# Expert layer on one chip: second product in two parts, loads respaced, last division in halves, first loads reordered

### What is the reference?

```python
def _L0_attn_ref(hidden_states, Wq, bq, Wk, bk, Wv, bv, Wo, bo, ln_w, ln_b):
    x = layernorm(hidden_states) * ln_w + ln_b
    q, k, v = (x @ W + b for each).reshape(B, S, 16, 64)
    q, k = l2norm(q), l2norm(k)
    state = q
    for _ in range(2):
        att = softmax(einsum('bqhd,bkhd->bqhk', state, k))
        state = einsum('bqhk,bkhd->bqhd', att, v)
    return hidden_states + state.reshape(B, S, 1024) @ Wo + bo

def _L0_ffn_ref(x, norm_w, w1, w3, w2, gate_w, a1, b1, a3, b3, a2, b2):
    t = rmsnorm(x) * norm_w
    weights = top-2 of softmax(t @ gate_w.T), renormalised      # 8 experts
    h1 = (t @ w1.T) + 2 * (t @ a1.T) @ b1.T      # per expert, rank 16, F = 4096
    h3 = (t @ w3.T) + 2 * (t @ a3.T) @ b3.T
    act = silu(h1) * h3
    out_e = act @ w2.T + 2 * (act @ a2.T) @ b2.T
    return sum over experts of weights * out_e

xn = _layernorm(x)                                # x is (16, 2048, 1024)
s = _L0_attn_ref(xn, ...)
g = _silu(_L0_ffn_ref(xn, ...))
return x + s * g
```

### What was edited?

In the steps of the first sequence that carry work for the second sequence's tokens (`fl % 8` in 4 and 6), the second product is made in two parts, the first two of its four passes where it stood and the other two behind that work; VectorE's and ScalarE's taking up of its sum moves behind their work on the slice, and in all other steps VectorE's sum moves ahead of the finishing of tiles. SyncE's loads of tokens, routing and finishing inputs for a chunk wait until 12 slices of it are done. The last division of attention is made in two halves of 256 columns, the first ahead of an output tile and the second behind `select(0)`. The first loads are issued in another order with a semaphore of their own, and a silu of one column is put ahead of the expert stage.

```diff
+def next_tokens(b, fl):
+    return b + 1 < NB and fl < NQ * NF and fl % 8 in (4, 6)
 # SyncE, start
-                    if i == 0:
-                        for n, dst in enumerate((lnwbc, lnbbc, nwbc)):
-                            e.dma_start(out=dst, in_=rows_h[n, :].partition_broadcast(128)).then_inc(c_rows, 16)
+                    if i == 1:
+                        for n, dst in enumerate((lnwbc, lnbbc)):
+                            e.dma_start(out=dst, in_=rows_h[n, :].partition_broadcast(128)).then_inc(c_ln, 16)
                     if i == 2:
+                        e.dma_start(out=nwbc, in_=rows_h[2, :].partition_broadcast(128)).then_inc(c_rows, 16)
 # SyncE, expert stage
+            def put_out(i):
+                e.wait_ge(z_f, NT * b + i + 1)
+                e.dma_start(out=out_h[b, 128 * i:128 * (i + 1), :], in_=xf[i % 3]).then_inc(out_st[i % 3], 16)
             for i in range(NT):
                 tc = i // 4
-                if i >= 2:
-                    (store of tile i - 2)
+                if i % 4 == 0 and tc >= 1:
+                    put_out(i - 2)
+                    put_out(i - 1)
+                    e.wait_ge(h_act, 2 * (NFQ * b + NF * tc + 12))
+                    if tc + 1 < NQ:
+                        e.wait_ge(rr_s, NQ * b + tc)
+                        tokens_in(tc + 1)
+                        routing_in(tc + 1)
+                if i % 4 >= 2:
+                    put_out(i - 2)
                 e.dma_start(out=sf[i % 2], in_=ssp[b, i]).then_inc(sf_ld[i % 2], 16)
                 if i >= 3:
                     tile_out(e, b, i - 3)
                 e.dma_start(out=xf[i % 3], in_=x_h[b, 128 * i:128 * (i + 1), :]).then_inc(xf_ld[i % 3], 16)
-                if i % 4 == 3 and tc < 2:
-                    e.wait_ge(rr_s, NQ * b + tc + 1)
-                    tokens_in(tc + 2)
-                    routing_in(tc + 2)
 # TensorE: output projection's claims
-                if n % 8 == 0:
+                if n == LATE:
+                    e.wait_ge(a_half, 3 * (b + 1))
+                    e.wait_ge(a_fin, 2 * NU * (b + 1) - 1)
+                elif n % 8 == 0:
                     e.wait_ge(a_fin, 2 * NU * b + NU + NPAIR * (n // 8 + 1))
+                if n == LATE + 4:
+                    e.wait_ge(a_fin, 2 * NU * (b + 1))
 # TensorE, expert stage; second(wl, ks) is the old block with k in ks
+                split = next_tokens(b, fl)
                 if fl >= LAG:
+                    second(fl - LAG, range(2 if split else KG))
                 (adapters' difference of slice fl, L1017, as before)
-                    if b + 1 < NB:
-                        if fl % 8 == 4:
-                            transposes(b + 1, fl // 8)
-                        if fl % 8 == 6:
-                            logits(b + 1, fl // 8)
+                if split:
+                    if fl % 8 == 4:
+                        transposes(b + 1, fl // 8)
+                    else:
+                        logits(b + 1, fl // 8)
+                    if fl >= LAG:
+                        second(fl - LAG, range(2, KG))
 # ScalarE
+            e.activation(lnt[:, 0:1], gw[:, 0:1], AF.Silu)
             (in a split step the copy of a chunk's first sums goes behind silu[1])
 # VectorE, end of attention
             sums_out(1, NU - 1)
+            half_divided()              # columns 0 to 255: reciprocal, sum, product
             out_half(LATE - 1)
-            divided(1, NU - 1)
             select(0)
+            divided(1, NU - 1, slice(256, 512), rdl)
 # VectorE, expert stage, one step
                     e.tensor_tensor(act[0][fl % 2], silu[0], h3w[0], ALU.mult).then_inc(h_act, 1)
+                if not next_tokens(b, fl):
+                    sums_add(fl - LAG)
                 (finishing of tile fl - LAG - 1: L1554, L1557)
-                (the add of fl - LAG into outacc, L1564, in every step)
                 (h3w[1], act[1], comb: L1568, L1570)
+                    if next_tokens(b, fl):
+                        sums_add(fl - LAG)
```

More of the change, by code:

```diff
@@ L298, in build_program @@
     rden = r4(20480, 512, F32)
+    rdl = r4(0, 256, F32)
     second = rden
@@ L368, in sums_place @@
         return rot["J", b, j + 1] if j < 7 else rot["Q", b, j]
+    c_ln = sem("c_ln")
     c_rows = sem("c_rows")
@@ L410, in build_program @@
     a_fin = sem("a_fin")
+    a_half = sem("a_half")
     n_sq = sem("n_sq")
@@ L584, in sp_program @@
             e.wait_ge(d_mm, 2 * NT * (b + 1))
+            def put_out(i):
+                e.wait_ge(z_f, NT * b + i + 1)
+                e.dma_start(out=out_h[b, 128 * i:128 * (i + 1), :], in_=xf[i % 3]).then_inc(out_st[i % 3], 16)
             for i in range(NT):
                 tc = i // 4
-                if i >= 2:
-                    e.wait_ge(z_f, NT * b + i - 1)
-                    e.dma_start(out=out_h[b, 128 * (i - 2):128 * (i - 1), :], in_=xf[(i - 2) % 3]
-                                ).then_inc(out_st[(i - 2) % 3], 16)
+                if i % 4 == 0 and tc >= 1:
[8 more added lines that the diff above has]
+                    put_out(i - 2)
                 e.dma_start(out=sf[i % 2], in_=ssp[b, i]).then_inc(sf_ld[i % 2], 16)
@@ L594, in sp_program @@
                 e.dma_start(out=xf[i % 3], in_=x_h[b, 128 * i:128 * (i + 1), :]).then_inc(xf_ld[i % 3], 16)
-                if i % 4 == 3 and tc < 2:
-                    e.wait_ge(rr_s, NQ * b + tc + 1)
-                    tokens_in(tc + 2)
-                    routing_in(tc + 2)
-            for i in range(NT - 2, NT):
-                e.wait_ge(z_f, NT * b + i + 1)
-                e.dma_start(out=out_h[b, 128 * i:128 * (i + 1), :], in_=xf[i % 3]).then_inc(out_st[i % 3], 16)
+            put_out(NT - 2)
+            put_out(NT - 1)
         for n in range(3):
@@ L645, in pool_program @@
                 e.wait_ge(x_ld[0], 16)
-                e.wait_ge(c_rows, 48)
+                e.wait_ge(c_ln, 32)
                 for h in range(2):
@@ L654, in pool_program @@
                         e.wait_ge(t_mm, 2 * i - 2)
+                    if i == 0:
+                        e.wait_ge(c_rows, 16)
                     e.tensor_tensor(nx_buf(0, i), xt[0][i % 7], nwbc, ALU.mult).then_inc(l_nx, 1)
@@ L958, in pe_program, with second @@
                     low_rank_in(0)
+            def second(wl, ks):
+                g, tt = wl // KG, wl % KG
+                r = rot["O", b, wl]
+                last = g % 8 == 7
+                if ks[0] == 0:
+                    e.wait_ge(h_cmb, KG * (NFQ // KG * b + g + 1))
+                    e.wait_ge(w2_ld[g % 2], 16 * (NFQ // KG // 2 * b + g // 2 + 1))
+                    if last:
+                        e.wait_ge(rr_s, NQ * b + g // 8 + 1)
+                    take(e, r)
+                for k in ks:
+                    for h in range(2):
+                        mm = e.matmul(pair(r)[:, 512 * h:512 * (h + 1)],
+                                      comb[g % 2][:, 512 * k + 128 * tt:512 * k + 128 * (tt + 1)],
+                                      w2s[g % 2][:, D * k + 512 * h:D * k + 512 * (h + 1)],
+                                      start=(k == 0), stop=(k == KG - 1 and not last))
+                if ks[-1] == KG - 1:
+                    if last:
+                        for h in range(2):
+                            mm = e.matmul(pair(r)[:, 512 * h:512 * (h + 1)], rrs[:, 128 * tt:128 * (tt + 1)],
+                                          b2c[:, 512 * h:512 * (h + 1)], start=False, stop=True)
+                    mm.then_inc(o_mm, 1)
             for fl in range(NFQ + LAG):
@@ L1154, in act_program, with sums_begin @@
                     e.activation(v, v, AF.Exp, scale=-0.5).then_inc(l_rs, NT)
+            e.activation(lnt[:, 0:1], gw[:, 0:1], AF.Silu)
+            def sums_begin(wl):
+                ro = rot["O", b, wl]
+                e.wait_ge(o_mm, NFQ * b + wl + 1)
+                if wl == 0:
+                    late_stored(e, b)
+                if wl >= NF:
+                    e.wait_ge(z_f, NT * b + 4 * (wl // NF - 1) + wl % KG + 1)
+                e.activation(outacc[wl % KG], pair(ro), AF.Copy).then_inc(pair_free[ro[0]], 2)
             for fl in range(NFQ + LAG):
@@ L1164, in act_program @@
                 wl = fl - LAG
[L1165 to L1173, removed]
+                first_sums = 0 <= wl < NFQ and wl // KG % 8 == 0
+                if first_sums and not next_tokens(b, fl):
+                    sums_begin(wl)
                 if fl < NFQ:
@@ L1178, in act_program @@
                     e.activation(silu[1], pair(r)[:, 0:512], AF.Silu).then_inc(pair_free[r[0]], 1)
+                if first_sums and next_tokens(b, fl):
+                    sums_begin(wl)
                 if wl >= 0 and wl // KG % 8 == 7:
@@ L1242, in next_norm @@
                 if i == 0:
-                    e.wait_ge(c_rows, 96)
+                    e.wait_ge(c_ln, 64)
                 e.wait_ge(xn_ld[i % 2], 16 * (i // 2 + 1))
@@ L1253, in next_norm @@
```

(30 more changed lines are left out.)

### What did one profiled run look like?

One profiled execution on the slowest core, in us unless ns is written; L12 is line 12 of the kernel. 1 busy time (PEld: TensorE's weight loads), 2 busy tenths in 40 slices (PEclk: granted clock), 3 DMA queues, 4 the chain that ended last, 5 costly groups with the idle time before them and its releaser, 6 DMA issues.

```text
span 4399.0 us, 66561 instructions; the slowest of 8 cores (4371.2 to 4399.0 us)
## 1 busy us (share of the span) xinstructions
PE 4146.3 (94%) x19200; PEld 1618.0 (37%) x19200; DVE 2886.7 (66%) x4122; ACT 2602.0 (59%) x2952; POOL 633.2 (14%) x780
## 2 busy tenths in 40 slices
PE   5999999999998999899999999999999999999998
PEld 3322222333333444444443222223333344444443
DVE  7455555778885666667644555656777767666666
ACT  5799989999962222222227999899999621212121
POOL 3333322100001111111112222211000010000010
PEclk9999999999999999999999999999999999999999
DMA  6356822001235463745430000010002244646453
GB/s 164 46 72 77 97 25 53 15 25 54 84 109 154 139 203 133 209 144 186 134 119 8 11 6 11 1 39 1 25 30 68 94 157 141 194 135 195 134 188 124
DMA packets 108996, 418.33 MB, mean 95 GB/s; under 512 B 16048, under 2 KB 16048, under 8 KB 98608
## 3 DMA queue, kind: packets, MB, share of 16 engines
q0 software_dynamic: 62176, 287.68, 25.0%
q1 hardware_dynamic: 46480, 126.38, 9.7%
HBM read 418.04 MB, written 72.88 MB: 112 GB/s over the span
## 4 chain that ended last, share of the span: by engine, by line
PE 80%; ACT 7%; DVE 5%; issue 4%; DMA 3%; POOL 0%; DVEq 0%; ACTq 0%; SPq 0%; POOLq 0%
PE ps L971 19%; PE ps L863 18%; PE ps L848 10%; PE ps L1002 9%; PE ps L843 7%; ACT r L1125 7%; PE ps L787 4%; DMA r<-wfb 3%; PE ps L900 3%; PE ps L986 2%; PE ps L977 2%; PE ps L1017 2%; PE ps L775 1%; PE ps L795 1%; DVE r L1564 1%
## 5 line engine op out<-in xcount | busy, mean ns | idle before, releaser
L1125 ACT ACTIVATE r<-ps 128x1024 bf16<-128x1024 f32 x2048 | 1965.3, 1030 | 184.1 <-PE ps L863 91.8
L863 PE MATMUL ps<-r 128*128 128x512 bf16 x4096 | 1186.6, 382 | 12.1 <-DVE r L1384 11.4
L971 PE MATMUL ps<-r 128*128 128x512 bf16 x4096 | 936.1, 382 | 74.8 <-DVE r L1568 35.3
L1163 ACT ACTIVATE r<-ps 128x512 f32<-128x512 f32 x256 | 153.1, 598 | 831.4 <-PE ps L977 827.6
L848 PE MATMUL ps<-r 128*128 128x512 bf16 x2048 | 607.4, 378 | 22.2 <-ACT r L1125 19.2
L971 PEld LDWEIGHTS ps<-r 128*128 128x128 bf16 x4096 | 400.4, 98 | 563.6 <-issue 96.1
L863 PEld LDWEIGHTS ps<-r 128*128 128x128 bf16 x4096 | 339.7, 97 | 465.5 <-issue 186.4
L715 POOL DMA_DIRECT2D r<-wfb x256 | 135.2, 528 | 2438.6 <-PE ps L986 1541.5
L1002 PE MATMUL ps<-r 128*128 128x512 bf16 x2048 | 483.7, 379 | 1.6 <-DVE r L1539 1.6
L843 PE MATMUL ps<-r 64*128 64x512 bf16 x2048 | 400.9, 384 | 47.1 <-ACT r L1125 40.8
L1397 DVE RECIPROCAL r<-r 128x512 f32<-128x512 f32 x128 | 428.3, 3346 | 0.0
(11 more groups left out here) (140 smaller groups left out, 3771.8 us busy)
## 6 DMA issues: line engine op xcount, KB each, us to landing
r<-wfb POOLq DMA_DIRECT2D x256, 608.0 KB, 4.7
r<-w2b POOLq DMA_DIRECT2D x64, 1024.0 KB, 7.4
r<-x SPq DMA_DIRECT2D x88, 512.0 KB, 7.5
wfb<-wf POOLq DMA_DIRECT2D x32, 608.0 KB, 9.4
r<-ssp SPq DMA_DIRECT2D x32, 512.0 KB, 10.3
out<-r SPq DMA_DIRECT2D x32, 512.0 KB, 4.4
ssp<-r SPq DMA_DIRECT2D x24, 512.0 KB, 3.7
w2b<-w POOLq DMA_DIRECT2D x8, 1024.0 KB, 21.3
```

The costliest lines, as they stand in the source:

```text
L863: mm = e.matmul(acc[h], v[:, c, 64 * h:64 * h + 128], att[t % 4][:, 512 * h:512 * (h + 1)], start=(c == 0), stop=(c == NT - 1))
L971: e.matmul(pair(r)[:, 512 * br:512 * (br + 1)], w[:, D * br + 128 * c:D * br + 128 * (c + 1)], nx[n][:, :, c, :], start=(c == 0), stop=False)
L1125: e.activation(att[t % 4], pair(r), AF.Exp).then_inc(pair_free[r[0]], 2)
```

### How fast was the old version?

| | |
|---|---|
| time, median of 3 runs | 4410.86 us (4408.28 to 4925.49) |
| time of the profiled execution | 4400.59 us |
| span of its slowest core (7) | 4399.0 us (cores 4371.2 to 4399.0) |
| TensorE busy | 4146.3 us, 94% |
| VectorE, ScalarE, GpSimd busy | 66%, 59%, 14% |
| mean granted TensorE clock, core 7 | 0.992 |
| second product L1002 | 2048 matmuls, 483.7 us busy |
| weight slices, L715 | 256 loads of 608 KB, 4.7 us to landing (median) |
| reciprocals L1397 | 128 of 128x512, 3346 ns each |

### What happened to the run time?

Run time went down by 0.85%.

| | before | after |
|---|---|---|
| time, median | 4410.86 us | 4371.40 us (5 runs, 4367.45 to 4892.86) |
| ratio, 95% interval | | 0.9915 [0.9895, 0.9934] |
| profiled execution, its slowest core's span | 4400.59, 4399.0 us | 4371.71, 4370.1 us |
| mean of the eight cores' spans | 4389.4 us | 4351.2 us |
| mean granted TensorE clock of the cores | 0.9924 | 0.9935 |

The kernel is 0.85% faster by the ratio (the two medians differ by 39.5 us), which is "within 2%" as forecast and inside the range of 4322 to 4378 us; the sum of the prediction was 67 us. Executions in which one die ran at a clock of 0.84 (the 4892.86 us) are left out of the ratio.

The account below looks back on a forecast made before the run. TensorE, busy 94% of the span, was taken to bound the kernel, with its idle time to be won. Terms of 30 + 24 + 4 + 3 + 4 + 2 = 67 us off 4410.9 gave 4344 us, range 4322 to 4378.

Parts of the forecast that it names:

- within 2%: Outcome class for the whole kernel's time, changed by no more than 2% either way; given a chance of 0.85.
- The gap behind the inserted work: Behind inserted tiles of the first sequence, TensorE's 35.3 us wait for the bank VectorE reads nearly all closes: 30 us.
- The waits for weight slices: In the expert stages, moving half the other transfers to slice 12 takes away most of 34.8 us of waits: 24 us.
- The slower case that the prediction feared: Loads issued together at slice 12 hold up slices and low-rank product, 15 us per chunk: 4464 us; over 2% slower 0.03.
- The end of the kernel: In the last tiles, ScalarE's 1.07 us leaves a tile's period of 5.1 us, three times: 4 us.
- The other small terms: Last division's wait 4 us, first silu's wait 3 us, reordered first loads 2 us.
- The output projection's waits: At attention's last division, a wait of 7.7 us goes by about half: 4 us.
- The wait for the first silu: At the first silu, 4.1 us, mostly the function's switch, which a small early silu takes: 3 us.
- The first attention step: At the kernel's start, the reordered first loads were counted at 2 us.

### Why was the prediction right about the outcome and wrong about three of its steps?

The change made the kernel 39.5 us faster (4410.86 to 4371.40 us, ratio 0.9915 [0.9895, 0.9934]). The main cause is the closed gap behind each tile of the next sequence that is threaded into the first sequence's expert stage: TensorE's wait for the bank that VectorE still reads fell from 35.3 to 3.3 us. With the split of the second product and the late taking up of its sum both undone, and all else as changed, that wait is 38.3 us and the kernel is no faster than before (1.0007 [0.9985, 1.0029]).

- **The gap behind the inserted work, predicted at 30 us: right.** The prediction said that half of the second product, put behind the inserted tile, and the sum moved behind VectorE's read of the bank together close it. The wait fell by 32 us. With the late sum alone 16.2 us of it are left and the ratio is 0.9962, so the late sum does not do it alone; the half product alone was not run.
- **The waits for weight slices, "Moving half of them to slice 12 should take away most; I count 24 us": wrong, and the largest miss.** The waits for weight slices went from 27.4 to 25.9 us as the mean of the cores, and with the loads put back where they had been the kernel takes the same time (0.9904 [0.9875, 0.9933]). The prediction saw that a burst caused the waits, but not that the change sends out a burst of its own: tokens, routing and the finishing inputs of two tiles, nine transfers in 14 us, with a DMA share of 0.97 at 190 GB/s in a stretch of 8 us there. In chunks 1 and 2 of both sequences the waits only moved, from in front of slices 8 and 9 (counted from 0) to in front of slices 15 and 16. With these loads spread over the chunk (9, 12, 16, 20 and 24 slices) every such wait in chunks 1 to 3 is gone and the kernel takes 4337.8 us (0.9844 [0.9824, 0.9864]); with the routing's loads of chunks 2 and 3 cut to a sixteenth, so that most of the work on them is done with the routing of two chunks before, it takes 4337.9 us. By the Trainium skill, page "DMA: Bandwidth & Descriptors", section "Issuing engines are not separate DMA queues", transfers issued by different engines run on the same 16 DMA engines and interleave there. The trace agrees: the slices are issued by GpSimd, the burst by SyncE, and TensorE waited up to 10.1 us for a slice on the slowest core. The slower case that the prediction feared, 15 us more in each of six chunks, did not come: chunk 3 of either sequence has no such wait before or after.
- **Left out: what the new order of sum and finishing does in the middle of the stage.** The change makes VectorE add up the second product before it finishes a tile with the attention output, in all steps without inserted work; the prediction counted this only at the end. In each step with a finished tile VectorE now idles about 1 us for the second product before a sum, with the finishing still to do, and its product for the low-rank sum comes late: TensorE's wait there rose from 5.4 to 23.6 us. With the finishing first again in all steps but the last ones it is 6.6 us, and the kernel takes 0.9881 [0.9846, 0.9915] of before. By their size these waits are what cancels the small gains of the rest of the change; no run undid the rest alone.
- **The end of the kernel, predicted at 4 us: wrong in size, 1.8 us.** The prediction took ScalarE's 1.07 us out of the period of a tile, three times, which makes 3.2 us by its own row. The period fell by more, from 5.1 to 3.7 us, but then the last tile waits 2.31 us for the load of its attention output, a wait that the prediction did not have. From TensorE's last product to the end it was 17.28 us and is 15.44 us (means of the cores). At the end of the first sequence a wait of 3.4 us of the next projections for VectorE's last sums is gone too, which was not predicted; which edit did it was not tried.
- **The other small terms came out near their size.** The output projection's waits fell from 7.7 to 5.0 us, by 2.7 where 4 were predicted; of what is left 1.5 are for the half division and 3.5 for banks that VectorE frees at the output tiles and in `select`. The wait for the first silu, 4.1 us, is gone: before, a table load of 1283 ns stood ahead of it, twice, and now it runs in idle time. But TensorE's wait for VectorE's multiplication in the same steps rose from 4.7 to 6.7 us, so 2.1 us are won where 3 were predicted. The Trainium skill, page "ScalarE: Activation LUTs", section "What ACT_TABLE_LOAD costs", gives about 1283 ns for the load itself and about as much again for a drain; the trace agrees on the load. The first attention step starts 1.4 to 4.4 us earlier, 2.6 us as the mean (2 predicted).

Added up, as means of the cores: 32 us for the bank and 4.7 for a wait on ScalarE in the same gap, against 18.2 given back at the low-rank sum, are the bulk. All of TensorE's waits together fell by 29.3 us (221.5 to 192.2), and the end by 1.8: 31 of the 38 us by which the mean span fell. The granted clock rose from 0.9924 to 0.9935, by an estimate 0.0011 x 4350 = 5 us, most of the rest.

That the total came out inside the range is thus partly luck: the 24 us of the slices, of which 1.5 came, and the 18 us that weren't seen were met only in part by a gap that gave 37 us instead of 30 and by gains that were not counted, and a range of 22 us down and 34 us up held the rest.

### What carries over to other kernels?

Moving a burst of loads moves the waits that it causes; ask which transfers still go out together at the new place, and look at the DMA share and GB/s of that stretch, since a full share at a low rate names the loads that are dear per byte. On an engine that works in order, put work whose inputs are long there ahead of work that waits for a product still running, above all when the engine's time in such a step is as long as the step. Where a gap is closed by two edits, cost the read that frees the buffer from its own earliest start, not by the work taken from in front of it.

### What did the runs show of the hardware that was not expected?

- A wait of TensorE for a slice can cost more than its length: after an idle of 10.1 us the next 16 matmuls took 6.28 us instead of 3.62, with a mean granted clock of 0.60 over the 8 us around them (0.76 over the 8 us before, without a matmul), where 0.50 is the lower of the two levels, 1.2 GHz.
- The routing's loads, 256 KB each, landed 15.5 us (median) after their issue where the tokens' 1 MB took 7.1 us; with the loads spread it was 9.9 and 9.4 us. In the same 8 us of the kernel the DMA engines moved 190 GB/s at a share of 0.97 with them in the burst, and 316 GB/s at 1.00 with a sixteenth of them.
- The sum of the waits for slices differs from core to core in one execution of the same program (12.3 to 40.3 us in the changed kernel), and the time is the slowest core's. With the loads apart the eight spans lie within 12 us (4323.3 to 4335.1) instead of 38 us (4332.1 to 4370.1), so the time, which is the slowest core's, gained more than the mean did: 33.6 us against 21.
